# Heads innermost in the shifted scores of a two-layer decoder, selection matrices made on chip, and a new order of the statements

### Which function is being tuned?

```python
x = ln(x + self_attention(x))                       # SELF
x = ln(x + relative_attention(x, ctx))              # CROSS0
x = ln(x + fp4_ffn(x))
x = ln(x + ema(x))
x = ln(x + attention(x, ctx, bias))                 # CROSS1
x = ln(x + ternary_conv_ffn(x))

def rel_shift(x):                                   # in relative_attention
    b, h, q, k = x.shape
    x = jnp.pad(x, ((0, 0), (0, 0), (0, 0), (1, 0)))
    return x.reshape(b, h, k + 1, q)[:, :, 1:, :].reshape(b, h, q, k)

scores1 = einsum('bhqd,bhkd->bhqk', q + r_w_bias, k)
scores2 = rel_shift(einsum('bhqd,hkd->bhqk', q + r_r_bias, pos_enc @ Wk + bk))
attn = softmax(where(mask == 1, -1e9, (scores1 + scores2) / sqrt(D)))
```

### Which lines change?

The four heads of a group become the innermost index of `padded`, of `rel` and of the DRAM tensor; the engines that write and read them do so with a stride of four numbers. The sixteen 0/1 matrices are no longer loaded: VectorE clears `sel` and copies slices of the identity into it. The load of the mask comes after that of `in_x`. On all engines the statements stand in a new order, written out one by one. Position scores are interleaved with the last slots of SELF, and the work of CROSS0, CROSS1 and the stages between them is reordered. `fill(n)` adds eleven dummy matmuls in nine places, and a `keep_warm(7)` stands ahead of the first `keep_warm(6)`; the other `keep_warm` calls keep their numbers. The core of the diff:

```diff
-        c16 = sb("c16", [128, 19, 128], F16)
+        c16 = sb("c16", [128, 3, 128], F16)
+        sel = sb("sel", [128, 4 * G, 128], F16)
-        padded = sb("padded", [128, H, SKEW])
-        rel = sb("rel", [128, QT, H, T])
+        padded = sb("padded", [128, G, SKEW, HG])
+        rel = sb("rel", [128, QT, G, T, HG])
-        scores_x2 = nc.dram_tensor("scores_x2", (H, T * SKEW), F32, kind="Internal").ap()
+        scores_x2 = nc.dram_tensor("scores_x2", (G, T * SKEW * HG), F32, kind="Internal").ap()
...
-                rows = scores_x2[HG * g:HG * g + HG].rearrange("h (q c) -> q h c", c=SKEW)
-                sp.dma_start(rows[HALF * t:HALF * t + HALF], padded[:, HG * g:HG * g + HG, :]
+                rows = scores_x2[g].rearrange("(q c) -> q c", c=SKEW * HG)
+                sp.dma_start(rows[HALF * t:HALF * t + HALF], padded[:, g, :, :].rearrange("p c j -> p (c j)")
...
-                rows = scores_x2[HG * g:HG * g + HG, T:T + T * T].rearrange("h (q c) -> q h c", c=T)
-                sp.dma_start(rel[:, u, HG * g:HG * g + HG, :], rows[HALF * t:HALF * t + HALF]
+                rows = scores_x2[g, T * HG:(T + T * T) * HG].rearrange("(q c) -> q c", c=T * HG)
+                sp.dma_start(rel[:, u, g, :, :].rearrange("p c j -> p (c j)"), rows[HALF * t:HALF * t + HALF]
...
-                            pe.matmul(shifted_place(p, j, c), rel[:, u, HG * g + j, HALF * c:HALF * c + HALF], ident,
+                            pe.matmul(shifted_place(p, j, c), rel[:, u, g, HALF * c:HALF * c + HALF, j], ident,
                                       start=(j == 2 * p and c == 0), stop=False, is_transpose=True)
...
-                        dve.tensor_tensor_reduce(rel_sum[:, j % 2, :], rel[:, u, HG * g + j, :],
+                        dve.tensor_tensor_reduce(rel_sum[:, j % 2, :], rel[:, u, g, :, j],
...
-                act.activation(padded[:, head:head + 2, 1:SKEW], ps[:, bank, :].rearrange("p (j c) -> p j c", j=2), ACT.Copy
+                act.activation(padded[:, g, 1:SKEW, 2 * p:2 * p + 2].rearrange("p c j -> p j c"),
+                               ps[:, bank, :].rearrange("p (j c) -> p j c", j=2), ACT.Copy
...
+            def fill(n):
+                for _ in range(n):
+                    pe.matmul(ps[:, MISC, :], ident16, sel[:, 0:G, :].rearrange("p g r -> p (g r)"), start=True, stop=True)
...
+            def select_blocks(kind, b):
+                rows = sel[:, G * kind:G * kind + G, :].rearrange("p g (j r) -> p (g j) r", r=BLOCK)
+                dve.tensor_copy(rows[:, :, PROD_ROW + b * HD:PROD_ROW + b * HD + HD],
+                                ident16.rearrange("p (h d) -> p h d", d=HD)).then_inc(S["sel_steps"], 1)
...
+            select_queries(3, 0, 2)
+            select_max(SELF, 7)
...
+            positions(0, 0, 0)
+            positions(0, 0, 1)
+            shifted(SELF, 6)
+            weighted(SELF, 5)
+            positions(0, 1, 0)
+            positions(0, 1, 1)
+            weighted(SELF, 6)
+            shifted(SELF, 7)
+            positions(0, 2, 0)
+            positions(0, 2, 1)
+            weighted(SELF, 7)
```

More of the change, by code:

```diff
@@ L310, in _ @@
         def _(pool):
[L311 to L324, removed]
             def key_stack(i, b):
@@ L444, in select_keys @@
                     o = ps[:, bank, (g % 2) * T:(g % 2) * T + T]
-                    pe.matmul(o, c16[:, 8 + g, :], kh[:, i % 2, :], start=True, stop=False)
-                    last = pe.matmul(o, c16[:, 12 + g, :], kl[:, i % 2, :], start=False, stop=not extra)
+                    pe.matmul(o, sel[:, 8 + g, :], kh[:, i % 2, :], start=True, stop=False)
+                    last = pe.matmul(o, sel[:, 12 + g, :], kl[:, i % 2, :], start=False, stop=not extra)
                     for n, (lhsT, rhs) in enumerate(extra):
@@ L903, in f1_up @@
                 last.then_inc(S["hid_up"], 1)
+            pe.wait_ge(S["sel_steps"], 1)
+            keep_warm(7)
+            pe.wait_ge(S["sel_steps"], 1)
+            keep_warm(6)
+            pe.wait_ge(S["ld_a"], 16)
+            pe.matmul(ps[:, 0, 0:T], wq0, xT, start=True, stop=True).then_inc(S["q0_proj"], 1)
+            pe.wait_ge(S["ld_a"], 16)
+            project_keys(K_SELF, wk0, xT, 1)
+            values(SELF, wv0, xT, 2)
+            pe.wait_ge(S["ld_c16"], 16)
+            select_keys(K_SELF, 0, 4)
@@ new lines, in _ @@
+            select_keys(K_SELF, 1, 5)
+            select_queries(0, 0, 6)
+            select_queries(0, 1, 7)
+            pe.wait_ge(S["ld_x"], 16)
+            project_keys(K_REL, wkx, posT, 3)
+            pe.wait_ge(S["ld_columns"], 16)
+            scores(SELF, 0)
+            pe.wait_ge(S["v_ready"], 1)
+            pe.wait_ge(S["k1_hi"], 1)
+            pe.wait_ge(S["k1_lo"], 1)
+            scores(SELF, 1)
+            pe.wait_ge(S["q0_stack"], 1)
+            select_keys(K_REL, 0, TAIL)
@@ new lines, in _ @@
+            pe.wait_ge(S["q0_stack"], 2)
+            select_keys(K_REL, 1, MISC)
+            pe.wait_ge(S["k0_all"], 1)
+            project_keys(K_CROSS0, wkx, cT, 4)
+            scores(SELF, 2)
+            pe.wait_ge(S["k1_all"], 2)
+            select_max(SELF, 0)
+            scores(SELF, 3)
+            select_max(SELF, 1)
+            pe.wait_ge(S["mask_ready"], 1)
+            pe.wait_ge(S["k0_all"], 2)
+            pe.wait_ge(S["k2_lo"], 1)
+            shifted(SELF, 0)
+            select_keys(K_CROSS0, 0, TAIL, masked)
@@ new lines, in _ @@
+            scores(SELF, 4)
+            select_max(SELF, 2)
+            shifted(SELF, 1)
+            pe.wait_ge(S["k2_all"], 1)
+            weighted(SELF, 0)
+            select_max(SELF, 3)
+            shifted(SELF, 2)
+            weighted(SELF, 1)
+            shifted(SELF, 3)
+            scores(SELF, 5)
+            weighted(SELF, 2)
+            weighted(SELF, 3)
+            scores(SELF, 6)
+            select_max(SELF, 4)
+            turn_out(SELF, 0, TAIL)
+            pe.wait_ge(S["q_max"], slot(SELF, 4) + 1)
@@ new lines, in _ @@
+            fill(1)
+            select_max(SELF, 5)
+            shifted(SELF, 4)
+            scores(SELF, 7)
+            shifted(SELF, 5)
+            select_max(SELF, 6)
+            select_keys(K_CROSS0, 1, 0, masked)
+            pe.wait_ge(S["q_max"], 7)
+            turn_y0(0)
+            pe.wait_ge(S["att"], 1)
+            weighted(SELF, 4)
+            project_query(0)
+            select_queries(3, 0, 2)
+            select_max(SELF, 7)
+            pe.wait_ge(S["k2_all"], 2)
+            pe.wait_ge(S["q1_lo"], 1)
@@ new lines, in _ @@
+            turn_weights(0)
+            turn_out(SELF, 1, TAIL)
+            keep_warm(5, SHIFT_BANK)
+            positions(0, 3, 0)
+            pe.wait_ge(S["ld_rows"], 16)
+            pe.wait_ge(S["consts"], 5)
+            pe.wait_ge(S["att"], 2)
+            values(CROSS0, wvx, cT, TAIL, bias=True)
+            positions(0, 3, 1)
+            turn_y0(1)
+            keep_warm(3, SHIFT_BANK)
+            keep_warm(1, SHIFT_BANK)
+            project_query(1)
+            pe.wait_ge(S["x2_taken_a"], taken_a[-1])
@@ new lines, in _ @@
+            pe.wait_ge(S["x2_taken_d"], taken_d[-1])
+            scores(CROSS0, 0)
+            pe.wait_ge(S["v_ready"], 2)
+            select_queries(1, 1, TAIL)
+            select_queries(3, 1, 2)
+            pe.wait_ge(S["w_taken"], 1)
+            relative(0)
+            pe.wait_ge(S["q3_stack"], 3)
+            positions(1, 0, 0)
+            select_max(CROSS0, 0)
+            positions(1, 0, 1)
+            positions(1, 1, 0)
+            shifted(CROSS0, 0)
+            pe.wait_ge(S["q_max"], slot(CROSS0, 0) + 1)
@@ new lines, in _ @@
+            fill(1)
+            scores(CROSS0, 1)
+            relative(1)
+            positions(1, 1, 1)
+            scores(CROSS0, 2)
+            select_max(CROSS0, 1)
+            positions(1, 2, 0)
+            shifted(CROSS0, 1)
+            relative(2)
+            scores(CROSS0, 3)
+            select_max(CROSS0, 2)
+            shifted(CROSS0, 2)
+            positions(1, 2, 1)
+            relative(3)
+            pe.wait_ge(S['q1_stack'], 2)
+            weighted(CROSS0, 0)
+            positions(1, 3, 0)
@@ new lines, in _ @@
+            select_max(CROSS0, 3)
+            shifted(CROSS0, 3)
+            positions(1, 3, 1)
+            weighted(CROSS0, 1)
+            scores(CROSS0, 4)
+            weighted(CROSS0, 2)
+            weighted(CROSS0, 3)
+            pe.wait_ge(S["x2_taken_a"], 12)
+            turn_out(CROSS0, 0, LEFT[0])
+            select_max(CROSS0, 4)
+            pe.wait_ge(S['x2_taken_a'], taken_a[-1] + 2 * G)
+            turn_weights(1)
+            relative(4)
+            scores(CROSS0, 5)
+            shifted(CROSS0, 4)
@@ new lines, in _ @@
+            relative(5)
+            pe.wait_ge(S['w_taken'], 2)
+            turn_att(CROSS0, 0, RIGHT[0])
+            project_out(CROSS0, 0, wox, RIGHT[0])
+            scores(CROSS0, 6)
+            select_max(CROSS0, 5)
+            shifted(CROSS0, 5)
```

(221 more changed lines are left out.)

760 lines of the change are left out of this document (259 added, 501 removed).

### What did one profiled run look like?

One profiled execution on the slowest core, in us unless ns is written; L12 is line 12 of the kernel. 1 busy time (PEld: TensorE's weight loads), 2 busy tenths in 40 slices (PEclk: granted clock), 3 DMA queues, 4 the chain that ended last, 5 costly groups with the idle time before them and its releaser, 6 DMA issues.

```text
span 169.8 us, 3277 instructions; the slowest of 8 cores (163.8 to 169.8 us)
## 1 busy us (share of the span) xinstructions
PE 127.2 (75%) x1196; PEld 85.2 (50%) x1196; DVE 98.6 (58%) x309; ACT 74.2 (44%) x172; POOL 60.1 (35%) x93
## 2 busy tenths in 40 slices
PE   6659799979903829907959989686998699977840
PEld 1547477657603618505648855344335587733420
DVE  0056983787503341503344758895796986479962
ACT  3126667686410625510433462141115478749440
POOL 7006991298700500320000101294811396116401
PEclk9978999999995675985896999996599999999997
DMA  6887000008969995989976000000000000000001
GB/s 105 152 267 236 5 4 4 2 0 129 85 100 208 202 161 114 209 119 162 190 142 173 6 0 0 0 0 4 0 0 0 0 6 0 6 0 0 4 0 31
DMA packets 10306, 12.00 MB, mean 71 GB/s; under 512 B 433, under 2 KB 9522, under 8 KB 10290
## 3 DMA queue, kind: packets, MB, share of 16 engines
q1 hardware_dynamic: 10290, 11.79, 36.8%
HBM read 7.44 MB, written 4.34 MB: 69 GB/s over the span
## 4 chain that ended last, share of the span: by engine, by line
DMA 33%; PE 26%; DVE 26%; issue 5%; ACT 4%; POOL 2%; SPq 1%; POOLq 0%; DVEq 0%; ACTq 0%
DMA scores_x<-padded 24%; PE ps L540 5%; DMA c<-dram_c 5%; DVE max_parts L1265 5%; DMA rel<-scores_x 4%; PE ps L524 4%; PE ps L483 3%; PE ps L512 2%; POOL rstd L351 2%; DVE y L1296 1%; DVE rel L1576 1%; PE ps L494 1%; PE ps L548 1%; DVE padded L1522 1%; ACT padded L1186 1%
## 5 line engine op out<-in xcount | busy, mean ns | idle before, releaser
L983 ACT ACTIVATE probs<-ps 128x512 f32<-128x512 f32 x48 | 26.2, 596 | 11.8 <-PE ps L524 11.7
L1256 DVE CUSTOM_DVE_ANT_0 rel_sum<-rel,ps 128x256 f32<-128x256 f32 x32 | 11.6, 418 | 32.3 <-DMA rel<-scores_x 31.2
L330 POOL TENSOR_SCALAR k_stack<-k_all,columns 128x512 f16<-128x512 f16 x28 | 22.7, 824 | 12.4 <-ACT k_all L954 12.4
L351 POOL TENSOR_TENSOR rstd<-var_eps,mhalf 128x1 f32<-128x1 f32 (+1 forms) x11 | 6.3, 572 | 56.9 <-DVE var_eps L1280 49.7
L579 PE MATMUL ps<-k_all 128*128 128x512 f16 x89 | 24.7, 421 | 1.2 <-DVE k_all L1385 1.2
L483 PE MATMUL ps<-k_stack,q_stack 128*128 128x256 f16 x96 | 16.5, 293 | 11.4 <-DVE neg_max L1256 11.3
L1265 DVE TENSOR_REDUCE max_parts<-ps 128x4 f16<-128x1024 f32 x16 | 19.0, 1224 | 3.6 <-PE ps L483 3.6
L973 ACT ACTIVATE q_max<-ps,columns 128x128 f16<-128x128 f32 x16 | 5.9, 367 | 27.1 <-PE ps L496 27.1
L512 PE MATMUL ps<-columns,rel 128*128 128x128 f32 x64 | 11.9, 348 | 7.3 <-issue 7.3
L524 PE MATMUL ps<-q_max,k_stack 128*128 128x128 f16 x192 | 16.7, 231 | 0.1
L540 PE MATMUL ps<-probs,v_aug 128*32 128x128 f32 x384 | 16.0, 287 | 0.9 <-ACT probs L983 0.9
(11 more groups left out here) (251 smaller groups left out, 238.2 us busy)
## 6 DMA issues: line engine op xcount, KB each, us to landing
scores_x<-padded SPq DMA_DIRECT2D x8, 514.0 KB, 13.0
rel<-scores_x SPq DMA_DIRECT2D x8, 512.0 KB, 8.1
c<-dram_c SPq DMA_DIRECT2D x1, 608.0 KB, 8.8
w_ffn<-dram_w_ffn SPq DMA_DIRECT2D x1, 560.0 KB, 9.8
in_x<-dram_in_x SPq DMA_DIRECT2D x1, 512.0 KB, 10.3
w<-dram_w SPq DMA_DIRECT2D x1, 512.0 KB, 9.6
in_a<-dram_in_a SPq DMA_DIRECT2D x1, 320.0 KB, 3.4
in_y<-dram_in_y SPq DMA_DIRECT2D x1, 256.0 KB, 9.1
```

Source lines behind the costliest of these rows:

```text
L330: pool.tensor_scalar(k_stack[i][:, j, 2 * b:2 * b + 2, :], k_all[:, i % 2, 2 * b:2 * b + 2, :], head_mask[:, j:j + 1], head_ones[:, j:j + ...
L351: pool.tensor_tensor(rstd[:, k, u:u + n], var_eps[:, k, u:u + n], mhalf[:, 0:n], ALU.pow).then_inc(S["rstd"], n)
L983: act.activation(probs[:, u, h:h + 2, :, :].rearrange("p h c t -> p (h c t)"), ps[:, SHIFT_BANK + p, :], ACT.Exp).then_inc(S["exp"], 1)
L1256: dve.tensor_tensor_reduce(rel_sum[:, j % 2, :], rel[:, u, HG * g + j, :], ps[:, j // 2, (j % 2) * T:(j % 2) * T + T], 1.0, -3.0e38, ALU.a ...
```

### What were the times without the change?

| what | before |
| --- | --- |
| time, median of 3 runs | 178.25 us (177.04 to 183.15) |
| span of the profiled execution, slowest core | 169.8 us |
| spans of the 8 cores | 163.8 to 169.8 us |
| busy: PE, DVE, ACT, POOL | 127.2, 98.6, 74.2, 60.1 us |

### Faster or slower?

New time over old: 0.897, so faster.

| what | before | after |
| --- | --- | --- |
| time, median | 177.86 us (177.04 to 183.15, 4 runs) | 160.42 us (158.82 to 161.81, 4 runs) |
| ratio of the times, 95% interval | 1 | 0.897 (0.890 to 0.905) |
| span of the profiled execution | 169.8 us | 157.0 us |
| its own time | not on record | 158.82 us |

The account below looks back on a forecast made before the run. The prediction took the kernel to be bound from 38.8 to 87.4 us by moving position scores to DRAM and back. Its terms, -14 + 2 - 3 - 3 - 1 = -19 us, gave 159 us from 178.25, range 150 to 168.

Parts of the forecast that it names:

- faster transfers of the position scores: Position-score transfers through DRAM: at 267 GB/s, 48.6 us shrink to 30 us; 4 us given back to engine work, -14 us.
- strides: Where engines write and read the scores: a 16-byte stride uses up part of the maxima's and turning matmuls' slack, +2 us.
- matrices made on chip: At the start: 512 of 608 KB leave the load that the first selections wait for until 10.5 us, -3 us.
- earlier first store: Position scores start before self attention's last slots, so the first store leaves some 3 us earlier than 38.8 us, -3 us.
- later stages: In the later stages, the new order of statements gains 1 us.
- The rival: Score stores: bytes set the rate, 48.6 us stay, strides double maxima's 418 ns; about 179 us (0.05 for within 2%).
- Between 38.8 and 87.4 us the kernel is bound by moving the position scores: Middle stage: shifted scores go to DRAM and back, DMA 93 to 97% busy at only 130 to 165 GB/s.
- 4 us more for the engines' work: In the position-score stage: the engines' own work shows once transfers shorten, giving back 4 of up to 18 us.
- dummy matmuls that cost nothing: Dummy matmuls in the new order: expected to cost nothing that counts.

### Why was the prediction right in the total and wrong in its parts?

The forecast was 159 us, made of -14 us for faster transfers of the position scores, +2 us for strides, -3 us for the matrices made on chip, -3 us for an earlier first store, and -1 us for the later stages. Measured were 160.42 us from 177.86 us, a ratio of 0.897 (0.890 to 0.905). The main cause is the layout, which makes the runs of contiguous bytes to and from DRAM four times as long (about 4 KB in place of 1 KB): put into the kernel before, with nothing else changed, it gave 161.83 us, ratio 0.919 (0.909 to 0.929). With the layout taken out of the kernel after, and all else of the change kept, the time was 177.82 us, ratio 0.995 (0.982 to 1.008). Two errors of the sum cancelled: the layout was worth more than the 12 us forecast for it with its strides, 15.6 us, and the other parts, put at 7 us together, gave 1.4 us on top of it by the medians. That the total came so close is in part luck. The rival, that a store goes by its bytes and not by its packets, did not happen: the same bytes landed in 7.1 in place of 13.0 us.

- "Between 38.8 and 87.4 us the kernel is bound by moving the position scores": right, and the step that carries the result. The chain of waits ran through stores there, VectorE waited 31.2 us for loads, and what follows the issue of the last load takes nearly as long in these four traces: 80.4 us before, 80.5 with the layout alone, 79.7 after, 81.9 with the layout taken out. So among these kernels a sooner last load is a shorter run, nearly microsecond for microsecond. It does not go on for ever: with half of every load left out the last load went out 4.8 us sooner still than after the change, and the span was only 2.2 us shorter, with 82.3 us behind the last load. The end of the stage was read too early: 87.4 us is where the chain leaves the DMA, but the last load went out at 89.4 us.
- The size of that term was off. The rate of the input loads, 267 GB/s, was taken for the new transfers; over stretches of 7 to 16 us with 93 to 99% of the DMA engines' time busy they moved 175 to 236 GB/s (265 GB/s in the best slice of 3.9 us), and from first store to last load the traces show 51.2 us before and 38.7 us with the layout alone, where the forecast had 30 us and 4 us more for the engines' work. For the layout, strides included, -14 + 2 = -12 us was forecast, and the times gave -15.6 us. The stage shrank by 12.5 us between the traces, so the rest of the 15.6 us is not in them: the traced execution of before was a quick one, some 3 us below the quickest timed run and 6 us below the median (171.6 us, an estimate from its span and the 1.8 us by which the times of both kernels exceed their spans). The trace of the kernel with the layout taken out is of an ordinary execution, and against it the last load of after is 15.5 us sooner and the span 17.7 us shorter.
- Longer runs, not strides or fewer bytes, are what acts: with runs of four heads kept and the strides on the engines taken out the time was 158.98 us, and the change takes only 0.52 of 12.00 MB away. By the Trainium skill, "DMA: Bandwidth & Descriptors", section Specifications, a transfer is at line rate from 512 bytes up; by that, runs of 1,028 bytes would have left nothing to gain and the layout would have changed little. The measurement decides against it here: the same 514 KB landed in 13.0 us as runs of about 1 KB and in 7.1 us as runs of about 4 KB. What about a short run costs the time was not tried. Where the runs begin in DRAM is not ruled out for the stores, whose rows lie 1,028 or 4,112 bytes apart. The loads begin at multiples of 1,024 bytes of the tensor in both layouts, and they too landed sooner, in 5.8 in place of 8.1 us, though they share the DMA engines with the stores.
- The strides, +2 us: no such cost could be measured. Evictions went from 606 to 1116 ns and maxima from 416 to 619 ns, yet without the strides only 1.4 us were won, within the spread, and from first store to last load it was 40.7 us with and without them (means of the eight cores). The Trainium skill, "SBUF — State Buffer", section "Door 1: The DMA port swizzle", says that consecutive accesses to the same line of 16 bytes go at full bandwidth and that each one that crosses to a new line pays a penalty. A stride of 16 bytes changes line at each element, and the two durations agree with it.
- The earlier first store, -3 us: the event came, the gain did not. It went out at 34.4 us in place of 38.2 us. With short runs that bought nothing, since the last load was even later (92.8 us). With long runs the stage took 42.9 us in place of the 38.7 us of the old order, and the last load went out at 77.3 and 78.4 us on the slowest cores, and at 75.5 us in both orders on the mean of the eight. The queue that issues the transfers waits 12.5 us for evictions in the new order and 2.1 us in the old one (means again). That the new places of the evictions among the exponentials cause this, and that it is what makes the stage longer, is read from the traces and was not tried by itself: without the strides the waits for evictions fell to 7.6 us and the stage stayed as long.
- The matrices made on chip, -3 us: far too much. With them loaded again the kernel took 161.05 us, 0.6 us more by the medians; its ratio, 0.917 (0.908 to 0.927), leaves room for a small cost. The first matmul with such a matrix then started 0.58 us later on the slowest core and no later on core 0, where the kernel before had started it 2.2 us later: the new order of loads, with the mask's behind, had already made most of that gain. That it is the mask's place alone is read from the traces and was not tried.
- The later stages, -1 us, and dummy matmuls that cost nothing: 0.7 us behind the last load in the traces of the slowest cores (0.8 us on the mean of the eight), less than this stretch differs among the variants of the kernel (79.3 to 82.3 us), and 159.79 us without the eighteen new dummies, no difference from 160.42 us that these runs resolve.

What order, matrices and dummies together are worth on top of the layout stays open, between nothing and about 2 us: 160.42 against 161.83 us is less than the runs spread, though the two ratios' intervals, to 0.905 and from 0.909, just don't meet; but without the layout they gave nothing (177.82 against 177.46 us). Why the traced execution of before was quicker than all timed ones was not settled.

### What carries over to other kernels?

When a stage waits for DMA with its engines over 90% busy, look at the packet sizes before the order of the statements: here an earlier start of the stage that was bound by its transfers only made it longer. Find the event after which the traces take nearly the same time, here the last load and 80 to 82 us on the mean of the cores, and price each part of a change by what it does to that event. A stride that nearly doubles the time of single instructions can be a good trade if those instructions hide behind the transfers: 606 to 1116 ns for an eviction cost the kernel nothing that could be measured. A total that comes out right proves none of its terms: 7 of the 19 us of this sum were put on parts that together gave 2 us at most.

### What did the runs show of the hardware?

- Runs of about 1 KB and of about 4 KB differ much, with all eight cores storing at once: a 514 KB store landed in 13.0 and 13.8 us (medians of the slowest core, two kernels) with short runs, in 6.9 to 9.6 us with long ones (six kernels).
- Long runs did not keep the stores and loads of this stage at the rate of the input loads. After the change one slice of 3.9 us reached 281 GB/s in the input loads and one reached 265 GB/s in this stage, but over longer stretches it was 203 GB/s at a busy share of 0.99 after the change and 236 GB/s at 0.96 with the layout alone, with stores and loads of the scores under way together.
- A stride of 16 bytes in SBUF costs ScalarE's write of 128x512 numbers 1116 in place of 606 ns and VectorE's read of 128x256 numbers 619 in place of 416 ns; the turning matmuls, which load the strided tile as weights, take 309 ns, with weight loads of 211 and 213 ns against 151 to 185 ns without the stride (three kernels).
- At the start, six dummy matmuls left the first projection at 634 to 794 ns; with thirteen it ran at 379 ns, but 1.9 us later. The granted clock read 1.00 in both stretches.
